# Layer 1 of a two-layer sequence kernel: the token-major logits made by transposing a copy of the slot-major logits instead of by a second product

**Profile.** How to read it: one execution, slowest core, us unless ns; L and a number is a source line. 1 busy time by engine, 2 the same in 40 slices (tenths; PEclk the granted TensorE clock), 3 DMA queues, 4 the chain that set the end, 5 groups by cost and what they waited for, 6 DMA issues and landing times. The chain is left out here.

```text
span 756.3 us, 14708 instructions
## 1 busy us (share of the span) xinstructions
PE 657.2 (87%) x4043; PEld 523.5 (69%) x4044; DVE 463.7 (61%) x1378; ACT 368.4 (49%) x818; POOL 256.5 (34%) x555
## 2 busy tenths in 40 slices
PE   4599989989670589889878899999999999999995
PEld 3488778878560588888864467777777777777773
DVE  5888788887532244434424667777777767777632
ACT  4478777778440234433411255454554444455442
POOL 3333856576545000000014433333443333343200
PEclk9699999989895699999999999999999999999999
DMA  4171111211112366666530000000000000000000
GB/s 136 37 216 54 59 49 40 64 55 41 34 38 69 134 198 184 182 201 201 174 118 17 8 8 15 15 14 14 8 13 10 10 14 14 14 15 8 8 8 14
DMA packets 44081, 47.51 MB, mean 63 GB/s; under 512 B 5200, under 2 KB 36240, under 8 KB 44048
## 3 DMA queue, kind: packets, MB, share of 16 engines
q1 hardware_dynamic: 42000, 42.91, 18.9%
q0 software_dynamic: 2048, 4.20, 1.9%
HBM read 35.10 MB, written 7.80 MB: 57 GB/s over the span
## 5 line engine op out<-in xcount | busy, mean ns | idle before, releaser
L1092 PE MATMUL banks<-xg_cols,w 128*128 128x128 f32 x624 | 80.8, 285 | 9.5 <-DMA w<-w_dram 8.8
L1092 PEld LDWEIGHTS banks<-xg_cols,w 128*128 128x128 f32 x624 | 75.8, 199 | 12.4 <-issue 11.8
L1121 ACT ACTIVATE gate<-banks,b_cols 128x128 f32<-128x128 f32 x156 | 44.6, 368 | 77.5 <-PE banks L1092 77.5
L1151 DVE SCALAR_TENSOR_TENSOR hidden<-banks,b_cols,gate 128x128 f32<-128x128 f32 x156 | 43.9, 344 | 38.8 <-ACT gate L1121 19.5
L1331 PE MATMUL banks<-ffn_w,act_cols 128*128 128x128 f32 x512 | 66.2, 278 | 0.7 <-ACT act_cols L1477 0.7
L1331 PEld LDWEIGHTS banks<-ffn_w,act_cols 128*128 128x128 f32 x512 | 60.7, 192 | 8.4 <-issue 6.8
L1325 PE MATMUL banks<-slots_cols,ffn_w 128*128 128x512 f32 x128 | 64.1, 606 | 0.8 <-ACT slots_cols L1492 0.8
L1525 POOL MEMSET v_rows<- 128x2 f32 x2 | 0.2, 102 | 151.4 <-POOLq L1025 151.4
L1477 ACT ACTIVATE act_cols<-banks 128x512 f32<-128x512 f32 x64 | 38.2, 597 | 26.9 <-PE banks L1325 26.8
L1082 PE MATMUL banks<-w,hidden 128*128 x312 | 43.2, 282 | 6.5 <-DVE hidden L1151 3.8
L1082 PEld LDWEIGHTS banks<-w,hidden 128*128 128x128 f32 x312 | 38.2, 193 | 10.1 <-issue 9.9
(11 more groups left out here) (235 smaller groups left out, 1652.4 us busy)
## 6 DMA issues: line engine op xcount, KB each, us to landing
w<-w_dram SPq DMA_DIRECT2D x40, 512.0 KB, 4.3
xg<-sorted_x SPq DMA_DIRECT2D x40, 64.0 KB, 1.9
sorted_y<-y_rows SPq DMA_DIRECT2D x39, 64.0 KB, 4.0
x_in_rows<-x_dram SPq DMA_DIRECT2D x16, 128.0 KB, 2.2
x_res<-x_dram SPq DMA_DIRECT2D x16, 128.0 KB, 2.4
xa<-normed SPq DMA_DIRECT2D x16, 128.0 KB, 2.2
stage<-normed SPq DMA_DIRECT2D x16, 128.0 KB, 2.1
out_dram<-final SPq DMA_DIRECT2D x16, 128.0 KB, 1.8
```

What stands on the lines that cost most here:

```text
L1092: last = pe.matmul(bank(u, k, c * P, (c + 1) * P), w1[parity][u][:, lo:lo + P], xg_cols[u][:, :], start=True, stop=True)
L1121: act.activation(gate[u][:, c, :], bank(u, 2, c * P, (c + 1) * P), ACT.Sigmoid, bias=b1_cols[:, bass.ds(e1 * GC + XC + c, 1)]).then_inc(ga ...
L1151: last = dve.scalar_tensor_tensor(hidden[u][:, c, :], bank(u, 1, c * P, (c + 1) * P), b1_cols[:, bass.ds(e1 * GC + c, 1)], gate[u][:, c, : ...
```

**Timings so far.**

| what | value |
|---|---|
| median of 3 runs (lowest, highest) | 760.89 us (759.53, 762.59) |
| the profiled execution's own time | 758.21 us |
| its span, first to last instruction | 756.3 us |
| PE busy | 657.2 us, 87% of the span |
| PEld busy | 523.5 us, 69% |
| DVE (VectorE) busy | 463.7 us, 61% |
| ACT (ScalarE) busy | 368.4 us, 49% |
| POOL (GpSimd) busy | 256.5 us, 34% |
| mean granted TensorE clock | 0.951 of full speed |

**Computes.**

```python
xn = rms_norm(x, gamma_x)                               # (16, 256, 128)
se = rms_norm(slot_embeds, gamma_slot)                  # (8, 64, 128): 512 slots
logits = einsum('bsd,etd->bset', xn, se)
dispatch = softmax(logits, axis=1)                      # over the 256 tokens, for each slot
slots = einsum('bsd,bset->betd', xn, dispatch)
processed = gelu(slots @ w1) @ w2
combine = softmax(logits.reshape(b, s, 512), axis=-1)   # over the 512 slots, for each token
out = einsum('bnd,bsn->bsd', processed, combine)
```

**Change tried.** The logits by slot no longer get one reduction. VectorE copies each of the four 128x256 blocks from PSUM to a new SBUF tile `slot_logits` with an instruction that also gives the block's row maxima (`accum_out`), the first two as soon as the first pair of blocks is ready; a fifth small instruction negates the four maxima into `slot_peak`. TensorE then makes the layout by token out of the copy with eight 128x128 transposes, where it had multiplied `xn_cols` by `slot_cols` again.

```diff
+        slot_logits = bufs("slot_logits", [P, SC, T])
+        slot_top = bufs("slot_top", [P, SC])
...
                             last = pe.matmul(by_slot(s), slot_cols[:, s * P:(s + 1) * P], xn_cols[uf][:, :],
                                              start=(s % 2 == 0), stop=False, skip_group_check=True)
-                        last.then_inc(S["by_slot_ready"][uf], 1)
+                            if s % 2:
+                                last.then_inc(S["by_slot_ready"][uf], 1)
...
                         pe.wait_ge(S["slot_shift_ready"][uf], nf * 2 + uf + 1)
+                        pe.wait_ge(S["slot_logits_ready"][uf], nf * SC + SC)
                         for j in range(NT):
-                            last = pe.matmul(banks[:, 4 + j, :], xn_cols[uf][:, j * P:(j + 1) * P], slot_cols[:, :],
-                                             start=True, stop=False, skip_group_check=True)
+                            for s in range(SC):
+                                last = pe.matmul(banks[:, 4 + j, s * P:(s + 1) * P],
+                                                 slot_logits[uf][:, s, j * P:(j + 1) * P], ident,
+                                                 is_transpose=True, start=(s == 0), stop=False,
+                                                 skip_group_check=True)
                         last.then_inc(S["by_token_ready"][uf], 1)
...
-                        dve.wait_ge(S["by_slot_ready"][uf], nf + 1)
-                        dve.tensor_reduce(slot_peak[uf][:, :], LT.rearrange("p b (c t) -> p (b c) t", t=T),
-                                          AX, ALU.max, negate=True).then_inc(S["slot_peak_ready"][uf], 1)
+                        for s in range(SC):
+                            dve.wait_ge(S["by_slot_ready"][uf], nf * 2 + s // 2 + 1)
+                            dve.tensor_scalar(slot_logits[uf][:, s, :], by_slot(s), 1.0, -3e38, ALU.mult, ALU.max,
+                                              accum_out=slot_top[uf][:, s:s + 1]).then_inc(S["slot_logits_ready"][uf], 1)
+                        dve.wait_ge(S["slot_logits_ready"][uf], nf * SC + SC)
+                        dve.tensor_scalar(slot_peak[uf][:, :], slot_top[uf][:, :], -1.0, None, ALU.mult
+                                          ).then_inc(S["slot_peak_ready"][uf], 1)
```

More of the change, by code:

```diff
@@ L1234, in two_layer_kernel @@
             xb_bias_ready xb_turned xb_cols_ready qk_ready qk_sq_ready qk_rms_ready q_rows_ready
-            k_rows_ready v_rows_ready kv_heads_ready xc_ready xn_ready xn_cols_ready by_slot_ready
+            k_rows_ready v_rows_ready kv_heads_ready xc_ready xn_ready xn_cols_ready by_slot_ready slot_logits_ready
             token_peak_ready by_token_shifted dispatch_ready token_shift_ready by_slot_shifted combine_ready
```

**Predicted.** TensorE, busy throughout the full steps, was taken as the bound; fourteen steps at 0.39 us (0.32 + 0.07) plus 0.84 in the last step gave 6.3, so 760.89 - 6.3 = 754.6 us, range 753 to 757.1 (8 in 10: 752.5 to 762).

**After the run.** The kernel now needs 0.7% less time.

Six runs of the changed kernel have a median of 756.17 us, against 761.03 us for six runs of the kernel before: ratio 0.993, 95% interval 0.9905 to 0.9955. (One of the six, at 3606 us, was a disturbed execution; the ratio leaves it out, and the other five have a median of 755.50.) On another chip, in the last set of experiments, the same kernel had a median of 753.29 against 761.52 us: ratio 0.9905, interval 0.988 to 0.993. So the change makes the kernel faster by 0.7% and 0.95%. The forecast was 754.6 us, a gain of 6.3 us or 0.83%, which lies in both intervals.

A forecast was written before the change was run, and what follows sets the result against it.

The forecast's parts named there:

- TensorE's saving of 0.84 us: On TensorE, two products taking 1.72 us a sequence go and eight transposes taking 0.88 come: 0.84 us less.
- What is late next: `att`: Behind the transposes TensorE waits for VectorE's `att`: 0.32 us gained a step, about half a microsecond becomes a wait.
- The price of the accumulator: What the accumulator read adds to each VectorE copy: p of 0.42 us assumed, between 0.345 and 0.64.
- p: Start-to-start time of VectorE's copies with accumulator, read included: 0.42 us assumed, 0.345 if the read is free.
- Rivals 1 and 2: VectorE's accumulator price: 1, slower, 763.0 or 765.8 us (harder part 0.09); 2, no tellable change, 759.1 us (0.29).
- T: When VectorE's copies and negation finish `slot_peak`: 562.32 + 4p, forecast 564.0, against the old reduction's end at 564.07.
- The 0.07 us at the turn of `q_rows`: TensorE already waits 0.10 us for `k_rows` ahead of this turn; an earlier `slot_peak` gains 0.07 us a step.
- "Whatever T loses is added one for one.": At the turn of `q_rows`, any delay of T lengthens the step equally, while gains are limited to 0.10 us.
- `token_peak` in time by 0.35: VectorE's `token_peak` stays at 571.16 while TensorE needs it at 571.51, so no new wait, 0.35 us to spare.
- The first step at nothing: The first sequence's step was counted with no gain.
- rival 3: On TensorE, transposes cost 0.27 us each (768 us) or the clock falls (772 us for one step); chance 0.04.
- The sum: Fourteen steps at 0.39 us give 5.5, the last step with F 0.84: together 6.3 us, making 754.6 us.

The follow-up runs named there:

- e6: The changed kernel with its eight transposes issued twice: 20.19 us a step against 19.80, one execution of 759.72 us.
- e4: The changed kernel with the first quarter of `process` moved ahead of the turn of `att`: 19.55 us a step, ratio to the kernel before 0.989.
- e7: e4 with the third quarter of `process` also moved, ahead of the addition of `slot_shift`: 19.32 us a step, median 746.6 us, ratio to the kernel before 0.9844.
- e2: The changed kernel with the second product kept on TensorE, so only VectorE's half changes: 20.16 us a step, one execution of 757.01 us.
- e3: The changed kernel with the old single reduction on VectorE and transposes of a constant tile: 19.80 us a step, one execution of 753.63 us.
- e1: The changed kernel with all four copies waiting for both pairs of blocks: periods of 20.25 to 20.33 and 20.62 to 20.69 us, one execution of 763.8 us.
- r1: The changed kernel run once more, unaltered, on another chip: median 753.29 us, span 750.4 us.
- r2: The kernel before run once more, unaltered, on the same chip as r1: median 761.52 us, span 756.5 us.
- e9: The changed kernel with the old second product kept in the first sequence's step only: 753.89 us, ratio to the kernel before 0.9914.

**Why the prediction was right, and where it was not.**

- **TensorE's saving of 0.84 us.** Right. In the last step with F, which has no `att`, the product had 1.72 us from its start to the next one's, the transposes have 0.88 (timeline before, then after):

```profile
727.01 1.88 PE L1397 MATMUL banks<-slot_cols,xn_cols 128*128 128x512 f32 x4
728.73 1.95 PE L1331 MATMUL banks<-ffn_w,act_cols 128*128 128x128 f32 x16
```
```profile
726.42 1.04 PE L1402 MATMUL banks<-consts,slot_logits 128*128 128x128 f32 x8
727.30 2.03 PE L1333 MATMUL banks<-ffn_w,act_cols 128*128 128x128 f32 x16
```

- **What is late next: `att`.** Right, and the main point: 0.32 us of 0.84 were to be gained, the rest to become a wait. From the start of L1390 (now L1393) to that of the output product behind it, 3.32 us became 2.95 (567.08 to 570.40; 569.18 to 572.13): 0.37. The 0.05 more come from the array being free: `process` starts 0.27 us behind the load of the first turn (570.97 to 571.24), where 0.11 and two pitches of 0.11 had been allowed. e6 shows the wait by filling it, e4 and e7 by using it.
- **The price of the accumulator.** p came out at 0.345, the lower end, against 0.42 assumed: the read takes 0.08 us inside the copies. Rivals 1 and 2 fall with it. At this p the formula for T no longer holds: it has the four copies in a row, but the third starts when the second pair of blocks is ready, 0.52 us after the second. The Trainium skill (VectorE: DVE Perf Modes, The DRAIN you can't avoid) has the next instruction start when the pipe is empty, and adds, which the prediction left out, that a next one that is not held starts earlier. Here a copy of 0.42 us is followed after 0.345: these pairs fit the second case.
- **The 0.07 us at the turn of `q_rows`.** This step failed. It said "TensorE is free at 565.45 ... A wait of 0.10 us is there already". Chunk 2's two records span 1.13 us in the earlier trace rows; with a single record of 0.59 the second begins 0.53 us after the first, not 0.43 as in the other chunks (two records of chunk 3 span 1.02). The chunk itself takes 0.96 us behind the small bfloat16 product, and `k_rows` was just in time. e2 shows that an earlier `slot_peak` is worth nothing, e3 that the gain is there without it. The sum hardly shows it, since 0.39 a step became 0.36: two errors of 0.05 and 0.07 of opposite sign, which is luck.
- **"Whatever T loses is added one for one."** Right as a direction, and too kind: e1 lost more than its delay in most steps, since the later `k_rows` falls on GpSimd's gather issue.
- **`token_peak` in time by 0.35.** The changed kernel has about 0.24, since the hand-over of 0.06, as behind `att`, was not counted and 0.05 more was gained ahead of it: in e4 the wait moved there after 0.25 us.
- **The first step at nothing.** Its length stayed (18.40 us between its turn of `xn` and the next step's, now 18.34). The clock was not foreseen there. The forecast named a granted clock under 1.00 in the full steps as a sign of being wrong, and this sign did come, in the first full step of the profiled execution; from the second on the clock is 1.00. The price was not that of rival 3, some 17 us for a step, but 1.4 to 2 us.
- **The length of a step.** 20.16 us is the common period, but 262.12 / 13 gives it by chance: twelve periods from 457.91 us on have a mean of 20.24, with the longer ones among them, and the last full step, without a turn of `xb`, is shorter.
- **The sum.** 6.3 us predicted. The traces give 5.6: 13 x 0.36 = 4.7 us, 0.18 in the fourteenth full step (the stretched negation beside e2) and 0.7 in the last step, where the first half of `process` runs 0.08 us longer than before (1.96 us to the addition of `slot_shift`, against 1.88): its first weight load follows the fourth gelu, which ends at 727.22. r1 against r2 shows 6.1 in spans, 0.9 of it ahead of the first sequence's step in code that is the same. The medians show 4.9 (5.5 without the disturbed execution) and 8.2. Executions of the kernel before alone lie between 757.35 and 765.54 us on the last chip, so that the forecast hits the medians within 2 us is in part luck, and what makes the 8.2 larger than the traces' sum stays open. The period is the test of the mechanism.

**What to carry to other kernels.**

When work is taken from the busiest engine, look for the first thing behind it that hangs on another engine: here it cut 0.84 us a step to 0.36, and moving other work into the gap, twice, brought the rest back. Before a gap between two instructions is called a wait, compare the pitch inside the instruction group ahead of it with the same group elsewhere in the step. A change that leaves VectorE's instructions at another time can cost more than the delay, when it moves them onto GpSimd's.

**What the runs showed of the hardware that was not expected.**

- An accumulator read behind a VectorE copy from PSUM takes 0.08 us. Four such pairs in a row (e1) have a pitch of 0.345 us, no more than the copy's 0.42 less the overlap of 0.08 of plain pairs.
- Some of VectorE's instructions from SBUF to SBUF are stretched beside GpSimd's: the negation of 128x4 from 0.17 to 0.40 us and the 128x256 maximum (`k_rows`) from 0.29 to 0.71 beside gather issues (e1), and to 0.60 and 0.82 beside `x_kept` (changed kernel). The Trainium skill (SBUF — State Buffer, Who interferes with whom) says that a `tensor_scalar` without an accumulator output can take a port pair that it shares with GpSimd, and that one then blocks the other; the trace agrees for these. The copies keep their 0.42 us, but they read PSUM as well as having such an output, so which of the two spares them is not shown. Nor is every overlap a stretch: at 630.96 `k_rows` takes 0.29 us within a gather issue (e1); what decides stays open.
- Behind the bfloat16 turn of `slot_peak`, which takes 0.15 us from its start to the next product's, the second record of a float32 product starts 0.53 instead of 0.43 us after the first.
- With transposes in place of products in the one step where TensorE has idle time, the granted clock fell in seven of seven executions, with products in one of five; from the second full step on, with twenty float32 transposes in each, it stayed at 1.00 until the tail. The Trainium skill (TensorE: Matmul & The Clock Gate, Part 4: PE-mode transpose) says that a transpose doesn't count as busy in the same way for the clock gate. e6, with as much TensorE time as the product had, agrees; e9, which fell with the product, shows that it isn't the whole of it.
